# Layer 0 experts of a two-layer metaformer: bias tables loaded with the norm, three weight blocks fetched between the scatters

## The chip, the cores and the metric

One Trainium2 chip; the kernel is one program on its 8 NeuronCores. Cores 0 to 3 work on image 0 and cores 4 to 7 on image 1; each of the four makes one share of the output rows, and all four do the whole of layer 0 for their image. No core waits for another. The time is that of the slowest core, in device microseconds; a kernel's time is the median of its runs. The cores share the chip's memories and their bandwidth.

## The reference

Two images of 256 channels and 48 x 48 points pass two layers. Each layer is a residual convolution or attention part and a residual mixture of experts. The part that matters here is the mixture of layer 0, for N = 2304 tokens of 256 channels, 8 experts, hidden size 1024:

```python
t = t + _L0_ffn_ref(_ln_t(t), Wr, br, ln_g, ln_b, W1, b1, W2, b2)
# in _L0_ffn_ref, with xt the tokens:
probs = softmax(xt @ Wr + br);  top_p, top_idx = top_k(probs, 2)
weights = top_p / top_p.sum()
xn = (xt - mean) * rsqrt(var + eps)
xe = xn * ln_g[e] + ln_b[e]
h = gelu(xe @ W1[e] + b1[e]);  y = h @ W2[e] + b2[e]
out = weights[0] * y[top_idx[0]] + weights[1] * y[top_idx[1]]
```

`ln_g[e]` is folded into the first weights, and `ln_b[e] @ W1[e]` joins `b1[e]` as a bias: for that bias the raw `W1` is needed once more.

## The kernel before, in words

The program is a series of blocks. In a block every engine has its own list of instructions and waits on semaphores; between two blocks all engines meet, and SP clears the semaphores of the block before. What one block issues may be waited for in a later one only if its semaphore isn't among those cleared, that is if it was not made by `core.sem`.

In layer 0 the attention block also casts the expert weights to two half-precision parts and writes them to DRAM (`w_scratch`, 2 MB per expert, ordered so that an indirect transfer with one row number per partition fetches an expert's block of 16 KB for each of 128 partitions). After `project_out` come the blocks of the mixture:

- `layer_norm` (L133 on) normalises the tokens to `xh` and `xl`. All four compute engines work; SP has nothing to do in it here.
- `route` (L1294 on) makes the choices `hots` and weights `comb`, most of it one DVE operation after another.
- `dispatch` (L1374 on) sorts the tokens. PE sums the choices to ranks (L1437, L1440) and transposes 18 tiles of 128 tokens (L1450); ACT copies each from PSUM to `rows` (L1469), four PSUM buffers deep; DVE makes the slot of every token from the ranks (L1488 to L1501); POOL writes each tile's rows to `x_sorted` in DRAM with two indirect scatters of 128 KB (L1531), one for each choice. Beside this the bias is made: SP loads `b1`, `ln_b` and the eight raw `W1` tables of 1 MB (L1414 to L1417); DVE puts `ln_b` into zero-padded columns `shift_cols` (L1502 to L1505); PE multiplies them with `raw` in four runs of 16 products (`shifted_bias`, L1419 to L1431) after all its transposes; ACT copies each run (L1472, two PSUM buffers deep); PE turns the result by 32 small products (L1461); and DVE adds `b1`, and picks each slot tile's bias (L1519 to L1523). Between slots and bias DVE makes `slot_weight` (L1506 to L1508), and `w_row`, the rows of `w_scratch` that each of 25 slot tiles needs (L1510 to L1515). POOL's last instruction waits for all scatters.
- `sorted_experts` (L1536 on) runs over 25 tiles of 256 slots. POOL fetches each tile's weights by an indirect gather (L1573) into a ring `w` of three blocks of 2 MB; the first three are issued at the block's start, and each later one when the tile three before has its output. SP loads the tile's rows from `x_sorted` (L1581, 256 KB, ring of four). PE transposes them (L1606), DVE casts them (L1667), PE makes the hidden products (L128 to L130) and the output products (L1631 to L1633).
- `add_tokens` (L1863 on) gathers each token's two results (POOL, L1899, 36 indirect gathers in a ring), DVE weighs and adds them (L1938, L1940), PE turns them, and DVE adds them to the stream `x_cm` (L1946).

Each list is written out by hand and each engine goes through it in order; nothing plans it.

Of the kernel before, what the change touches and what calls it, by code (L numbers as in the profile page):

```python
# [31 lines left out]
CT = C // P  # L32
HEADS, HD = 8, 32
# [8 lines left out]
E = 8  # L42
# [18 lines left out]
WHOLE = Span(N, P)  # L61
# [9 lines left out]
W_RUN = C * HIDDEN // P  # L71


class Core:
# [55 lines left out]
    return pe.matmul(out, w_lo, x_hi, start=False, stop=last)  # L130


def layer_norm(core, src, hi, lo, norm_const, eps_tile, span=WHOLE, whole=None, add_back=False, again=None, fetch=(), weights=()):  # L133

# [7 lines left out]
    nc = core.nc  # L142
# [3 lines left out]
    with ExitStack() as ctx:  # L146
# [21 lines left out]
        @block.sync  # L168
        def _(sp):
            for (source, _, _), stage, ready in zip(weights, stages, staged):  # L170
                sp.dma_start(stage[:], source).then_inc(ready, 16)
            for buffer, source in fetch:
                sp.dma_start(buffer[:], source).then_inc(fetched, 16)
            if fetch:
                sp.wait_ge(fetched, 16 * len(fetch))

# [1194 lines left out]
            then(dve.tensor_tensor(comb[:], prob[:], wide(rest), ALU.mult))  # L1371


def dispatch(core, xh, xl, hots, comb, w1, b1, ln_b, consts, ident, ident16, x_sorted, slot, slot_weight, w_row, tile_bias):  # L1374

# [3 lines left out]
    MT = HIDDEN // P  # L1379
    tri, all_ones, limits, tile_index, before, own_row, expert_number = consts  # L1380

    SIDE = P // HD
    RUNS = E // SIDE * 2
    with ExitStack() as ctx:
        rows = core.sb(ctx, "rows", [P, TT, 2 * C], F16)
        chosen = core.sb(ctx, "chosen", [P, TT + 1, E], F16)
# [11 lines left out]
        raw = core.sb(ctx, "raw", [P, E, CT, HIDDEN])  # L1398
# [7 lines left out]
        raw_in = [core.sem("raw_in") for _ in range(E // SIDE)]  # L1406
        turned, rows_ready, chosen_ready, ranked, step, slot_ready = (
            core.sem(n) for n in ("turned", "rows_ready", "chosen_ready", "ranked", "step", "slot_ready"))
        scattered = core.sem("scattered")
        block = ctx.enter_context(core.block())  # L1410

        @block.sync
        def _(sp):
            sp.dma_start(b1_all[:], b1).then_inc(small_in, 16)  # L1414
            sp.dma_start(shift[:], ln_b).then_inc(small_in, 16)
            for e in range(E):
                sp.dma_start(raw[:, e], w1[e].rearrange("(k p) h -> p k h", p=P)).then_inc(raw_in[e // SIDE], 16)  # L1417

        @block.tensor  # L1419
        def _(pe):  # L1420
            def shifted_bias(run):

                four, half = divmod(run, 2)
                pe.wait_ge(raw_in[four], 16 * SIDE)
                if run >= 2:

                    pe.wait_ge(rows_taken, run - 1)
                for k in range(CT):
                    for e in range(SIDE):
                        mm = pe.matmul(row_ps[e * HD:(e + 1) * HD, run % 2], shift_cols[:, four * SIDE + e, k],  # L1430
                                       raw[:, four * SIDE + e, k, half * 512:(half + 1) * 512], start=k == 0, stop=k == CT - 1)  # L1431
                mm.then_inc(rows_made, 1)
# [10 lines left out]
            for t in range(TT):  # L1443
# [5 lines left out]
                        col = part * C + k * P  # L1449
                        mm = pe.matmul(x_ps[:, t % 4, col:col + P], x[:, k, t * P:(t + 1) * P], ident16[:], start=True, stop=True)  # L1450
                mm.then_inc(turned, 1)
            pe.wait_ge(cols_set, 1)
            for run in range(RUNS):
                shifted_bias(run)

            pe.wait_ge(rows_taken, RUNS)
            for m in range(MT):
# [7 lines left out]
        @block.scalar  # L1465
        def _(act):
            for t in range(TT):
                act.wait_ge(turned, t + 1)
                act.activation(rows[:, t], x_ps[:, t % 4], ACT.Copy).then_inc(rows_ready, 1)  # L1469
            for run in range(RUNS):  # L1470
                act.wait_ge(rows_made, run + 1)
                act.activation(shift_rows[:, run], row_ps[:, run % 2], ACT.Copy).then_inc(rows_taken, 1)  # L1472

        @block.vector
        def _(dve):
            count = 0

            def then(ins):

                nonlocal count  # L1480
                count += 1
                ins.then_inc(step, 1)
                dve.wait_ge(step, count)

            dve.memset(chosen[:, TT], 0.0).then_inc(chosen_ready, 1)
            dve.tensor_tensor(chosen[:, 0:TT], hots[0][:], hots[1][:], ALU.add).then_inc(chosen_ready, 1)
            dve.wait_ge(ranked, 1)
            then(dve.tensor_copy(counts[:], rank_ps[:, TT * E:(TT + 1) * E]))  # L1488

# [9 lines left out]
                then(dve.tensor_tensor(picked[:], place[:], hots[s][:], ALU.mult))  # L1499
                then(dve.tensor_reduce(slot32[:, s], picked[:], AX.X, ALU.add))  # L1500
            dve.tensor_copy(slot[:], slot32[:]).then_inc(slot_ready, 1)  # L1501
            dve.memset(shift_cols[:], 0.0).then_inc(cols_zero, 1)  # L1502
            dve.wait_ge(small_in, 32)
            dve.wait_ge(cols_zero, 1)
            dve.tensor_copy(shift_cols[:, :, :, 0], shift[:]).then_inc(cols_set, 1)  # L1505
            for s in range(2):  # L1506
                then(dve.tensor_tensor(picked[:], comb[:], hots[s][:], ALU.mult))
                then(dve.tensor_reduce(slot_weight[:, s], picked[:], AX.X, ALU.add))  # L1508

            then(dve.tensor_tensor(begun[:], tile_index.unsqueeze(2).broadcast_to([P, TILES, E]),  # L1510
                                   first[:].unsqueeze(1).broadcast_to([P, TILES, E]), ALU.is_ge))
            then(dve.tensor_reduce(owner[:], begun[:], AX.X, ALU.add))
            then(dve.scalar_tensor_tensor(out=row32[:], in0=owner[:], scalar=float(P), in1=own_row.broadcast_to([P, TILES]),
                                          op0=ALU.mult, op1=ALU.add))
            then(dve.tensor_copy(w_row[:], row32[:]))  # L1515
            then(dve.tensor_tensor(begun[:], owner[:].unsqueeze(2).broadcast_to([P, TILES, E]),
                                   expert_number.unsqueeze(1).broadcast_to([P, TILES, E]), ALU.is_equal))
            dve.wait_ge(bias_made, 1)
# [6 lines left out]
        @block.gpsimd  # L1525
        def _(pool):
            pool.wait_ge(slot_ready, 1)
            for t in range(TT):
                pool.wait_ge(rows_ready, t + 1)
                for s in range(2):  # L1530
                    pool.indirect_dma_start(x_sorted, bass.IndirectOffsetOnAxis(ap=slot[:, s, t:t + 1], axis=0),  # L1531
                                            rows[:, t], None).then_inc(scattered, 16)
            pool.wait_ge(scattered, 16 * 2 * TT)


def sorted_experts(core, x_sorted, w_dram, w_row, tile_bias, ident16, y_sorted):  # L1536

    nc = core.nc
    MT = HIDDEN // P
    HR, W_RING, ROW_RING = 4, 3, 4  # L1540
    with ExitStack() as ctx:
        w = core.sb(ctx, "w", [P, W_RING, 4 * W_RUN], F16)
# [13 lines left out]
        w_in = [core.sem("w_in") for _ in range(W_RING)]  # L1556
        block = ctx.enter_context(core.block())

        def w1(ring, part, k, m):
# [400 lines left out]
def metaformer(nc, ins, out):  # L1960

    with ExitStack() as keep:
# [83 lines left out]
        with ExitStack() as ctx:  # L2046
            comb = core.sb(ctx, "comb", [P, TT, E])
            hots = [core.sb(ctx, "hot", [P, TT, E]) for _ in range(2)]
            slot, slot_weight = core.sb(ctx, "slot", [P, 2, TT], I32), core.sb(ctx, "slot_weight", [P, 2, TT])
            w_row = core.sb(ctx, "w_row", [P, TILES], I32)  # L2050
            tile_bias = core.sb(ctx, "tile_bias", [P, TILES, HIDDEN // P])
            with ExitStack() as inner:
                xh, xl = core.sb(inner, "xh", [P, CT, T], F16), core.sb(inner, "xl", [P, CT, T], F16)
                second_norm = core.sb(inner, "second_norm", [P, TT])
                layer_norm(core, x_cm, xh, xl, norm_const, eps5, again=(second_norm, 1e-5, eps_squared))
                core.end_phase()
                route(core, xh, xl, wr0, small["br"][:], comb, iota, hots=hots, factor=second_norm)
                core.end_phase()
                dispatch(core, xh, xl, hots, comb, ins["L0_ffn_W1"], ins["L0_ffn_b1"], ins["L0_ffn_ln_b"], sort_const, ident, ident16, x_sorted, slot, slot_weight, w_row, tile_bias)
                core.end_phase()  # L2060
            sorted_experts(core, x_sorted, w_dram, w_row, tile_bias, ident16, y_sorted)
# [151 lines left out]
```

## Time and profile before

| what | us |
|---|---|
| median of 3 runs | 1624.65 (1617.97 to 1625.21) |
| the profiled execution | 1626.6 |
| its span on the slowest core (7) | 1624.8 |
| spans of cores 0 to 3 | 1589.0, 1585.9, 1595.8, 1582.4 |
| spans of cores 4 to 7 | 1613.3, 1617.4, 1614.8, 1624.8 |
| on core 7: `layer_norm` of the mixture | 723 to 749 |
| `route` | 749 to 761 |
| `dispatch` | 761 to 839 |
| `sorted_experts` | 840 to 1148 |

The profile is one execution; core 7 is shown if nothing else is said. Times in it count from the first instruction. PE is TensorE's matmul, PEld its weight load, DVE is VectorE, ACT ScalarE, POOL GpSimd, SP SyncE; a name with a q is the engine's sequencer. A matmul's end is modelled. An entry "[idle before <- releaser]" says how long the engine had been idle and what ended that by the semaphore events; "issue" means that nothing in the profile accounts for it, and "remote" that the release came from no operation recorded for this core.

### The profile page before, as it was taken

The page shows a single profiled execution, that of the slowest core. Times are in us where ns is not written, and L with a number is a line of the kernel's source. Part 1 is how long each engine was busy: PE and PEld are TensorE (multiplying, and loading weights), DVE is VectorE, ACT ScalarE, POOL GpSimd, SP SyncE. Part 2 cuts the span into 40 slices and gives each one's busy share as a digit, 9 for nine tenths or more (in the row PEclk, how much of TensorE's full clock was granted, in tenths as well). Part 3 has the DMA queues.
Part 4 walks back from the last instruction along what each step waited for, and adds up shares of the span by engine and source line. Part 5 has one row for each costly group of instructions (what it writes and reads, how often), then busy time and mean ns, then how long its engine had stood idle before and what let it go on. Part 6 is the DMA issues. An engine that isn't in the chain of part 4 may idle for free. (4 is left out here: it accounts for less than half of the span.)

```text
span 1624.8 us, 50572 instructions; the slowest of 8 cores (1582.4 to 1624.8 us)
## 1 busy us (share of the span) xinstructions
PE 1318.4 (81%) x22415; PEld 982.9 (60%) x22415; DVE 932.1 (57%) x1624; ACT 834.6 (51%) x1332; POOL 687.3 (42%) x507
## 2 busy tenths in 40 slices
PE   4868999999999999966227999999547359788788
PEld 3524666767666666635016888888435248686556
DVE  4457878878888878336013444444147526455458
ACT  3313878888788887814004556555106325454234
POOL 3042357666556676732700000000543599700144
PEclk9967999999999999985558999999768779999969
DMA  3366131132132122001724666665222492521021
GB/s 108 117 176 208 46 103 60 60 101 75 60 94 81 60 85 86 29 0 50 275 81 165 209 247 233 228 253 195 77 62 82 123 180 55 120 70 36 1 80 41
DMA packets 90562, 179.22 MB, mean 110 GB/s; under 512 B 9112, under 2 KB 73224, under 8 KB 84840
## 3 DMA queue, kind: packets, MB, share of 16 engines
q1 hardware_dynamic: 83288, 114.12, 24.6%
q0 software_dynamic: 7056, 61.87, 10.7%
q8 instruction: 176, 2.88, 0.7%
q14 instruction: 42, 0.34, 0.1%
HBM read 128.16 MB, written 47.78 MB: 108 GB/s over the span
## 5 line engine op out<-in xcount | busy, mean ns | idle before, releaser
L880 DVE TENSOR_REDUCE part_max<-m_ps 128x1 f32<-128x512 f32 (+1 forms) x720 | 422.9, 630 | 98.3 <-PE m_ps L707 94.9
L853 ACT ACTIVATE prob<-s_ps 128x1024 f32<-128x1024 f32 x324 | 329.0, 1023 | 97.3 <-PE s_ps L726 94.6
L707 PE MATMUL m_ps<-ks,qs 96*32 96x512 f16 (+1 forms) x2880 | 264.8, 372 | 16.3 <-DMA ks<-qk_scratch 12.6
L960 POOL TENSOR_TENSOR prob<-prob 128x1024 f32<-128x1024 f32 x72 | 171.2, 2377 | 224.0 <-ACT prob L853 224.0
L726 PE MATMUL s_ps<-qs,ks 128*32 128x256 f16 x5184 | 218.4, 274 | 12.3 <-ACT prob L853 6.3
L738 PE MATMUL acc_ps<-prob,vs 128*32 128x256 f32 x2592 | 217.8, 381 | 4.9 <-ACT taken_sb L791 3.1
L726 PEld LDWEIGHTS s_ps<-qs,ks 128*32 128x32 f16 x5184 | 157.7, 97 | 72.9 <-ACT prob L853 14.4
L1102 PE MATMUL s_ps<-qs,ks 124*32 124x192 f16 x3520 | 134.7, 255 | 55.0 <-DMA ks<-qk_scratch 28.0
L1181 DVE TENSOR_SCALAR kept<-s_ps 128x768 f32<-128x768 f32 x110 | 105.2, 957 | 107.8 <-PE s_ps L1102 107.8
L1653 ACT ACTIVATE h<-h_ps,tile_bias 128x256 f32<-128x256 f32 x200 | 92.0, 460 | 130.6 <-PE h_ps L130 130.5
L1160 ACT ACTIVATE kept<-s_ps 128x768 f32<-128x768 f32 x110 | 89.3, 812 | 131.7 <-PE s_ps L1102 131.7
L1102 PEld LDWEIGHTS s_ps<-qs,ks 124*32 124x32 f16 x3520 | 110.3, 100 | 69.3 <-issue 56.7
L1573 POOL DMA_INDIRECT w<-w_scratch,w_row x25 | 23.5, 939 | 286.8 <-PE y_ps L1633 256.6
L1116 PE MATMUL acc_ps<-kept,vs 128*32 128x192 f32 x1760 | 132.6, 338 | 8.1 <-issue 5.0
L707 PEld LDWEIGHTS m_ps<-ks,qs 96*32 96x32 f16 x2880 | 98.0, 97 | 59.4 <-DVE part_max L880 28.0
L1682 DVE TENSOR_TENSOR hl<-h,hh 128x256 f16<-128x256 f32 x200 | 85.0, 425 | 79.0 <-ACT hh L1658 79.0
L738 PEld LDWEIGHTS acc_ps<-prob,vs 128*32 128x32 f32 x2592 | 90.5, 109 | 58.4 <-ACT taken_sb L791 10.2
L745 PE MATMUL acc_ps<-prob,ones 128*32 128x256 f32 x1440 | 120.2, 379 | 0.0
L128 PE MATMUL h_ps<-x,w 128*128 128x256 f16 x400 | 109.9, 275 | 0.0
L129 PE MATMUL h_ps<-x,w 128*128 128x256 f16 x400 | 109.9, 275 | 0.0
L130 PE MATMUL h_ps<-x,w 128*128 128x256 f16 x400 | 109.8, 275 | 0.0
L1631 PE MATMUL y_ps<-w,hh 128*128 128x256 f16 x400 | 109.0, 273 | 0.0
(263 smaller groups left out, 2621.5 us busy)
## 6 DMA issues: line engine op xcount, KB each, us to landing
raw<-in_L_ffn_W SPq DMA_DIRECT2D x24, 1024.0 KB, 9.0
w_scratch<-parts SPq DMA_DIRECT2D x16, 1024.0 KB, 5.0
ks<-in_penalties SPq DMA_DIRECT2D x18, 504.0 KB
ks<-qk_scratch SPq DMA_DIRECT2D x12, 576.0 KB, 10.5
x_sorted<-zero SPq DMA_DIRECT2D x5, 1280.0 KB, 12.5
rows<-x_sorted SPq DMA_DIRECT2D x25, 256.0 KB, 10.2
y_sorted<-y SPq DMA_DIRECT2D x25, 256.0 KB, 4.3
v_scratch<-v_tok SPq DMA_DIRECT2D x12, 384.0 KB, 2.6
```

The source lines that it names most:

```text
L128: pe.matmul(out, w_hi, x_hi, start=first, stop=False)
L129: pe.matmul(out, w_hi, x_lo, start=False, stop=False)
L130: return pe.matmul(out, w_lo, x_hi, start=False, stop=last)
L707: mm = pe.matmul(m_ps[quarter * HD:(quarter + 1) * HD, n % BANKS, 0:size], qs[unit % Q_RING][0:3 * HD, h, first:first + HD], ks[unit // Q_ ...
L726: mm = pe.matmul(s_ps[i % 2][quarter * HD:(quarter + 1) * HD, h], ks[unit // Q_UNITS][:, h, first:first + HD], qs[unit % Q_RING][:, h], st ...
L738: mm = pe.matmul(acc_ps[h * HD:(h + 1) * HD, 0:QB], vs[unit // Q_UNITS][:, kt, h * HD:(h + 1) * HD], prob[:, i % PROBS, h], start=kt == 0, ...
L745: mm = pe.matmul(acc_ps[h * HD:(h + 1) * HD, QB:2 * QB], ones[:], prob[:, i % PROBS, h], start=False, stop=False)
L853: act.activation(prob[:, i % PROBS], s_ps[i % 2][:], ACT.Exp, scale=SCALE).then_inc(weighed, 1)
L880: dve.tensor_reduce(part_max[:, b, h * Q_TILES + tile, run:run + 1], m_ps[:, n % BANKS, 0:KEY_RUNS[run][1]], AX.X, ALU.max).then_inc(item_ ...
L960: pool.tensor_tensor(prob2[:, pair % 2], prob[:, i % PROBS], prob[:, (i + 1) % PROBS], ALU.add).then_inc(paired, 1)
L1102: mm = pe.matmul(out.rearrange("p (b t) -> p b t", b=OWN_ROWS // BAND), ks[p % 2][:, h, key:key + CELL], queries_of(qs[g][:, h], block), s ...
L1116: mm = pe.matmul(acc_ps[h * HD:(h + 1) * HD, p % 2, 0:QUERIES], vs[g][:, row * CELLS + col, h * HD:(h + 1) * HD], kept[:, n % KEPT, h], st ...
```

## The change

`raw`, its semaphores, `w` and `w_in` are made outside the blocks that use them, so that their transfers can be begun in one block and waited for in another.

- SP issues the eight `raw` loads in `layer_norm`, not in `dispatch` (argument `begun`).
- In `dispatch` DVE sets `shift_cols` before it waits for the ranks, and makes `w_row` before `slot_weight`, with a semaphore for it.
- PE makes the four bias runs after the transposes of tiles 5, 9, 13 and 17, and ACT's copies stand there too.
- POOL fetches the weight blocks of slot tiles 0, 1 and 2 after the scatters of tiles 3, 8 and 13. `sorted_experts` starts its gathers with the fourth.

```diff
@@ layer_norm, SP
+            for buffer, source, arrived in begun:
+                sp.dma_start(buffer, source).then_inc(arrived, 16)
@@ dispatch, SP
-            for e in range(E):
-                sp.dma_start(raw[:, e], w1[e].rearrange("(k p) h -> p k h", p=P)).then_inc(raw_in[e // SIDE], 16)
@@ dispatch, PE
+    RUN_TILES, W_TILES = (5, 9, 13, 17), (3, 8, 13)
...
             def shifted_bias(run):
...
+                pe.wait_ge(cols_set, 1)
                 pe.wait_ge(raw_in[four], 16 * SIDE)
...
                 mm.then_inc(turned, 1)
-            pe.wait_ge(cols_set, 1)
-            for run in range(RUNS):
-                shifted_bias(run)
+                if t in RUN_TILES:
+                    shifted_bias(RUN_TILES.index(t))
@@ dispatch, ACT
                 act.activation(rows[:, t], x_ps[:, t % 4], ACT.Copy).then_inc(rows_ready, 1)
-            for run in range(RUNS):
-                act.wait_ge(rows_made, run + 1)
-                act.activation(shift_rows[:, run], row_ps[:, run % 2], ACT.Copy).then_inc(rows_taken, 1)
+                if t in RUN_TILES:
+                    run = RUN_TILES.index(t)
+                    act.wait_ge(rows_made, run + 1)
+                    act.activation(shift_rows[:, run], row_ps[:, run % 2], ACT.Copy).then_inc(rows_taken, 1)
@@ dispatch, DVE
             dve.tensor_tensor(chosen[:, 0:TT], hots[0][:], hots[1][:], ALU.add).then_inc(chosen_ready, 1)
+            dve.memset(shift_cols[:], 0.0).then_inc(cols_zero, 1)
+            dve.wait_ge(small_in, 32)
+            dve.wait_ge(cols_zero, 1)
+            dve.tensor_copy(shift_cols[:, :, :, 0], shift[:]).then_inc(cols_set, 1)
             dve.wait_ge(ranked, 1)
...
             dve.tensor_copy(slot[:], slot32[:]).then_inc(slot_ready, 1)
-            dve.memset(shift_cols[:], 0.0).then_inc(cols_zero, 1)
-            dve.wait_ge(small_in, 32)
-            dve.wait_ge(cols_zero, 1)
-            dve.tensor_copy(shift_cols[:, :, :, 0], shift[:]).then_inc(cols_set, 1)
...
-            then(dve.tensor_copy(w_row[:], row32[:]))
+            dve.tensor_copy(w_row[:], row32[:]).then_inc(w_row_ready, 1)
@@ dispatch, POOL
                     pool.indirect_dma_start(x_sorted, bass.IndirectOffsetOnAxis(ap=slot[:, s, t:t + 1], axis=0),
                                             rows[:, t], None).then_inc(scattered, 16)
+                if t in W_TILES:
+                    j = W_TILES.index(t)
+                    pool.wait_ge(w_row_ready, 1)
+                    pool.indirect_dma_start(w[:, j], None, w_dram, bass.IndirectOffsetOnAxis(ap=w_row[:, j:j + 1], axis=0)
+                                            ).then_inc(w_in[j], 16)
@@ sorted_experts, POOL
-            for j in range(TILES):
-                if j >= W_RING:
-
-                    pool.wait_ge(y_made, HALVES * (j - W_RING + 1))
+            for j in range(W_RING, TILES):
+                pool.wait_ge(y_made, HALVES * (j - W_RING + 1))
@@ metaformer
+            w = core.sb(ctx, "w", [P, W_RING, 4 * W_RUN], F16)
+            w_in = [nc.alloc_semaphore(name=f"w_in_ring{n}") for n in range(W_RING)]
             with ExitStack() as inner:
+                raw = core.sb(inner, "raw", [P, E, CT, HIDDEN])
+                raw_in = [nc.alloc_semaphore(name=f"raw_in{n}") for n in range(E // SIDE)]
...
-                layer_norm(core, x_cm, xh, xl, norm_const, eps5, again=(second_norm, 1e-5, eps_squared))
+                layer_norm(core, x_cm, xh, xl, norm_const, eps5, again=(second_norm, 1e-5, eps_squared), begun=[
+                    (raw[:, e], ins["L0_ffn_W1"][e].rearrange("(k p) h -> p k h", p=P), raw_in[e // SIDE]) for e in range(E)])
```

## Rows read from the trace of the kernel before

**Rows 1.** The cores: span and mean granted TensorE clock of each.

```profile
core 0: 1589.0 us, clock 0.902
...
core 4: 1613.3 us, clock 0.891
core 5: 1617.4 us, clock 0.894
...
core 7: 1624.8 us, clock 0.896
```

**Rows 2.** Timeline of core 7, `dispatch`: start, duration, engine, line, operation, [idle before, releaser].

```profile
762.20 12.98 SPq L1417 DMA_DIRECT2D raw<-in_L_ffn_W  x8
...
783.22 6.54 PE L1430 MATMUL row_ps<-raw,shift_cols 128*32 128x512 f32 x32 [12.24 <-DMA raw<-in_L_ffn_W]
...
803.73 0.60 ACT L1472 ACTIVATE shift_rows<-row_ps 128x512 f32<-128x512 f32 x1 [29.09 <-remote]
...
820.54 1.08 ACT L1472 ACTIVATE shift_rows<-row_ps 128x512 f32<-128x512 f32 x2 [16.21 <-remote]
...
825.63 6.99 PE L1461 MATMUL bias_ps<-ident,shift_rows 128*128 128x4 f32 x32 [0.71 <-ACT shift_rows L1472]
832.72 0.23 DVE L1519 TENSOR_TENSOR bias_all<-bias_ps,b_all 128x64 f32<-128x64 f32 x1 [62.80 <-PE bias_ps L1461]
...
837.39 1.82 DVE L1523 TENSOR_REDUCE tile_bias<-bias_parts 128x200 f32<-128x1600 f32 x1
```

**Rows 3.** Timeline of core 7: the ranks' copy, POOL's first and last scatter, the next stage's first loads.

```profile
763.12 0.17 DVE L1488 COPY counts<-rank_ps 128x8 f32<-128x8 f32 x1 [1.56 <-PE rank_ps L1440]
...
766.54 1.16 POOL L1531 DMA_INDIRECT x_sorted<-rows,slot  x1 [20.39 <-DVE slot L1501]
...
809.79 0.96 POOL L1531 DMA_INDIRECT x_sorted<-rows,slot  x1 [0.27 <-issue]
...
840.39 0.97 POOL L1573 DMA_INDIRECT w<-w_scratch,w_row  x1 [29.64 <-POOLq L88]
841.01 3.27 SPq L1581 DMA_DIRECT2D rows<-x_sorted  x4
```

**Rows 4.** Timeline of core 7, first tile of `sorted_experts`.

```profile
857.35 1.03 PE L1606 MATMUL x_ps<-ident,rows 128*128 128x128 f16 x8 [24.74 <-DMA rows<-x_sorted]
858.42 1.23 DVE L1667 CAST x<-x_ps 128x1024 f16<-128x1024 f32 x1 [19.21 <-PE x_ps L1606]
...
863.89 0.42 PE L128 MATMUL h_ps<-x,w 128*128 128x256 f16 x1
```

**Rows 5.** Core 7 by stretches: PE, PEld, DVE, ACT, POOL busy, clock, DMA share, GB/s.

```profile
723.00:749.00 26.00, 20.11 (x84) 16.39 (x84) 18.09 (x28) 13.32 (x26) 12.64 (x10) 0.66 0.00 1
785.00:800.00 15.00, 4.76 (x28) 1.05 (x20) 0.00 (x0) 0.00 (x0) 11.57 (x13) 0.61 0.98 360
841.00:863.00 22.00, 1.03 (x8) 0.77 (x8) 1.23 (x1) 0.00 (x0) 2.26 (x3) 0.50 0.90 330
```

**Rows 6.** ACT's waits in core 6, then core 0: total us, times, longest.

```profile
ACT shift_rows L1472 <- remote: 43.8, 2, 31.0
...
ACT shift_rows L1472 <- PE row_ps L1430: 29.2, 4, 16.0
```

**Rows 7.** Timeline of core 7, `add_tokens`: POOL's last gather of a series, DVE's wait.

```profile
1190.60 0.95 POOL L1899 DMA_INDIRECT picked<-y_sorted,slot  x1 [0.27 <-issue]
1197.91 0.96 DVE L1946 TENSOR_TENSOR x_cm<-t_ps,x_cm 128x768 f32<-128x768 f32 x1 [12.09 <-remote]
```

**Rows 8.** Queues of core 7 in 735:740, then 785:790: packets, MB, share of 16 engines.

```profile
q8 instruction: 1, 0.02, 1.4%
...
q8 instruction: 1, 0.02, 2.3%
```

**Rows 9.** DMA issues by line, whole span: engine, count, KB each, median us to landing.

```profile
y_sorted<-y SPq DMA_DIRECT2D x25, 256.0 KB, 4.3
...
shift<-in_L_ffn_ln_b SPq DMA_DIRECT2D x1, 8.0 KB, 3.5
```

More of the change, by code:

```diff
@@ L71 @@
 W_RUN = C * HIDDEN // P
+W_RING = 3
+SIDE = P // HD
 class Core:
@@ L130, in split_matmul, with layer_norm @@
     return pe.matmul(out, w_lo, x_hi, start=False, stop=last)
-def layer_norm(core, src, hi, lo, norm_const, eps_tile, span=WHOLE, whole=None, add_back=False, again=None, fetch=(), weights=()):
+def layer_norm(core, src, hi, lo, norm_const, eps_tile, span=WHOLE, whole=None, add_back=False, again=None, fetch=(), weights=(), begun=()):
     nc = core.nc
@@ L1371, in _, with dispatch @@
             then(dve.tensor_tensor(comb[:], prob[:], wide(rest), ALU.mult))
-def dispatch(core, xh, xl, hots, comb, w1, b1, ln_b, consts, ident, ident16, x_sorted, slot, slot_weight, w_row, tile_bias):
+def dispatch(core, xh, xl, hots, comb, raw, raw_in, b1, ln_b, consts, ident, ident16, x_sorted, slot, slot_weight, w_row, tile_bias, w, w_in, w_dram):
     nc = core.nc
@@ L1380, in dispatch @@
     tri, all_ones, limits, tile_index, before, own_row, expert_number = consts
-    SIDE = P // HD
     RUNS = E // SIDE * 2
+    RUN_TILES, W_TILES = (5, 9, 13, 17), (3, 8, 13)
     with ExitStack() as ctx:
@@ L1397, in dispatch @@
         bias_ps = core.ps(ctx, "bias_ps", [P, 512])
-        raw = core.sb(ctx, "raw", [P, E, CT, HIDDEN])
         shift_cols = core.sb(ctx, "shift_cols", [P, E, CT, HD])
@@ L1405, in dispatch @@
             core.sem(n) for n in ("small_in", "bias_made", "cols_zero", "cols_set", "rows_made", "rows_taken"))
-        raw_in = [core.sem("raw_in") for _ in range(E // SIDE)]
-        turned, rows_ready, chosen_ready, ranked, step, slot_ready = (
-            core.sem(n) for n in ("turned", "rows_ready", "chosen_ready", "ranked", "step", "slot_ready"))
+        turned, rows_ready, chosen_ready, ranked, step, slot_ready, w_row_ready = (
+            core.sem(n) for n in ("turned", "rows_ready", "chosen_ready", "ranked", "step", "slot_ready", "w_row_ready"))
         scattered = core.sem("scattered")
@@ L1501, in _ @@
             dve.tensor_copy(slot[:], slot32[:]).then_inc(slot_ready, 1)
-            dve.memset(shift_cols[:], 0.0).then_inc(cols_zero, 1)
-            dve.wait_ge(small_in, 32)
-            dve.wait_ge(cols_zero, 1)
-            dve.tensor_copy(shift_cols[:, :, :, 0], shift[:]).then_inc(cols_set, 1)
-            for s in range(2):
-                then(dve.tensor_tensor(picked[:], comb[:], hots[s][:], ALU.mult))
-                then(dve.tensor_reduce(slot_weight[:, s], picked[:], AX.X, ALU.add))
             then(dve.tensor_tensor(begun[:], tile_index.unsqueeze(2).broadcast_to([P, TILES, E]),
@@ L1514, in _ @@
                                           op0=ALU.mult, op1=ALU.add))
-            then(dve.tensor_copy(w_row[:], row32[:]))
+            dve.tensor_copy(w_row[:], row32[:]).then_inc(w_row_ready, 1)
+            for s in range(2):
+                then(dve.tensor_tensor(picked[:], comb[:], hots[s][:], ALU.mult))
+                then(dve.tensor_reduce(slot_weight[:, s], picked[:], AX.X, ALU.add))
             then(dve.tensor_tensor(begun[:], owner[:].unsqueeze(2).broadcast_to([P, TILES, E]),
@@ L1532, in _, with sorted_experts @@
                                             rows[:, t], None).then_inc(scattered, 16)
+                if t in W_TILES:
[3 more added lines that the diff above has]
+                                            ).then_inc(w_in[j], 16)
             pool.wait_ge(scattered, 16 * 2 * TT)
-def sorted_experts(core, x_sorted, w_dram, w_row, tile_bias, ident16, y_sorted):
+def sorted_experts(core, x_sorted, w, w_in, w_dram, w_row, tile_bias, ident16, y_sorted):
     nc = core.nc
     MT = HIDDEN // P
-    HR, W_RING, ROW_RING = 4, 3, 4
+    HR, ROW_RING = 4, 4
     with ExitStack() as ctx:
-        w = core.sb(ctx, "w", [P, W_RING, 4 * W_RUN], F16)
         rows = core.sb(ctx, "rows", [P, ROW_RING, HALVES, 2 * C], F16)
@@ L1555, in sorted_experts @@
         y_stored = [core.sem("y_stored") for _ in range(2)]
-        w_in = [core.sem("w_in") for _ in range(W_RING)]
         block = ctx.enter_context(core.block())
@@ L2058, in metaformer @@
                 core.end_phase()
-                dispatch(core, xh, xl, hots, comb, ins["L0_ffn_W1"], ins["L0_ffn_b1"], ins["L0_ffn_ln_b"], sort_const, ident, ident16, x_sorted, slot, slot_weight, w_row, tile_bias)
+                dispatch(core, xh, xl, hots, comb, raw, raw_in, ins["L0_ffn_b1"], ins["L0_ffn_ln_b"], sort_const, ident, ident16, x_sorted,
+                         slot, slot_weight, w_row, tile_bias, w, w_in, w_dram)
                 core.end_phase()
-            sorted_experts(core, x_sorted, w_dram, w_row, tile_bias, ident16, y_sorted)
+            sorted_experts(core, x_sorted, w, w_in, w_dram, w_row, tile_bias, ident16, y_sorted)
             core.end_phase()
```

## The prediction

> **What bounds the kernel now.** I read the list of cores first. Core 7 ends last, 36 us after core 0, with about the same clock [rows 1]. No core waits for another, so I follow core 7. The profiled execution took 1626.6 us for a span of 1624.8, so 1.8 us lie around the span; the median of the runs is 1624.65, 2 us lower. I take gains from the trace and subtract them from the median. About 0.5% (8 us) is what a measurement of this kernel can tell from no change.
>
> The timeline of the stage `dispatch` shows what ends it [rows 2]. The eight `raw` loads are issued at 762.2; PE waits 12.2 us for the first half and starts the bias runs at 783.2. The runs are done early, but ACT picks them up late: run 0 at 803.73, run 1 at 820.54. Run 3, 32 bias products (7.0 us) and DVE's last ten operations (832.72 to 839.21) follow in single file. POOL's 36 scatters had been issued by 810.75 [rows 3]. So the bias chain sets the end, some 26 us after the scatters. The next stage starts at 840.4 with three weight gathers and at 841.0 with four `rows` loads. PE turns the first tile only at 857.35 and has its first product at 863.89, 22.9 us after SP's first load [rows 4]. In that stretch the DMA engines are 90% busy at 330 GB/s over 22 us, 7.3 MB [rows 5]: three blocks of 2.1 MB (16 KB in each of 128 partitions) and 1 MB of rows. The rows are small and wait in a crowd made of weights.
>
> **Two waits that no operation explains.** ACT's waits for the runs are put down to "remote", 29.1 and 16.2 us, though PE had ended runs 0 and 1 by 789.8 [rows 2]. Core 6 has the same, 43.8 us in two waits; core 0 has none of it, and its four waits are for PE alone [rows 6]. Cores 4, 5 and 7 look like core 6, and cores 1 to 3 like core 0. It returns in `add_tokens`, where there is no `raw` load: DVE waits for a finished PE product until 1197.91, 6.4 us after POOL's last gather before it was out (1190.60 + 0.95) [rows 7]. In `dispatch` run 1 is taken 9.8 us after POOL's last scatter was out. The common factor is POOL issuing indirect transfers back to back, on cores 4 to 7. In both stages a signal from PE that falls due in the first 4 us of the row of issues arrives at once, and one that falls due 15 or more us in arrives late, the second of them only when the row is over. ACT's or DVE's signals to PE are prompt. This is an observation, not a mechanism that I can name, but it prices the change.
>
> **Part by part, core 7.**
> 1. *`raw` begun with the norm.* Eight SP issues (13.0 us of SP's queue [rows 2]) move to 723, where SP has nothing else. 8.4 MB at the 360 GB/s of the crowded stretch [rows 5] take 23 us, so they land by about 748 and `dispatch` (761) finds them there. Cost in the norm: between 0 and 23 us, if everything stood still; DVE, ACT, PE and POOL work in SBUF and PSUM there and DMA moves 1 GB/s [rows 5], so I take 0. What rests on it is the fetching of PE's instructions, one block in the norm: it occupied 1.4% of sixteen engines over 5 us (1.1 us of one engine) in the idle norm and 2.3% (1.8 us) in the crowded stretch [rows 8]. That says 1 us at most. Gain: PE's wait for `raw` goes.
> The Trainium skill (Runtime: NRT & Kernel Launch, Instruction fetch mechanics) says that a taken branch out of the resident pages forces a DMA fetch before execution goes on. By that rule block changes under the `raw` loads would stall; the trace agrees that fetches are DMA packets, and shows them longer by 0.7 us only. By the rule at its worst the sum would lose the rival "norm" below.
> 2. *The zero-padded columns set ahead of the ranks.* DVE now waits for `small_in` before it copies `counts`. The second small load is issued at 761.73 and takes 3.5 us [rows 9], so 765.2, and 0.3 for the copy; `counts` stood at 763.12 [rows 3]. Behind that wait are all slot operations, and POOL waits for them: the first scatter moves from 766.54 to 768.9, +2.4 us. Bounds 0 to 3. The four operations for `w_row` that DVE does next finish long before POOL wants them, after eight scatters.
> 3. *Three weight gathers between the scatters.* POOL has 39 issues instead of 36; the pitch of issues is 1.23 us (766.54 to 809.79 in 35 steps, less the long first [rows 3]), so +3.7 us. POOL's last issue is out at 810.75 + 2.4 + 3.7 = 816.9. Their 6.3 MB take 18 us of DMA at 360 GB/s in a stage that now lacks 8.4 MB, and the last has eight scatters (10 us) behind it on the queue, for its own 6 us: the scatters' landing stays as it is. With 3.5 us from issue to landing the end of the scatters is 815.9 + 3.5 = 819.4.
> 4. *PE's runs among the transposes.* Run 0 can start at 765.8, when the columns are set; each run is 16 products, 1.8 us at the full clock and 3.3 at half (32 took 6.54 [rows 2]), and ACT's copy 0.6. The last of 18 tiles was ready at 774.7; four runs with their copies make that 784 to 790 at the latest. POOL wants it 37 issues after 768.9, at 814, so all of it is hidden as long as PE's signals come. The bias products (7.0) then end between 791 and 797 at the latest, and DVE's 6.5 us are hidden too.
> 5. *First tile of `sorted_experts`.* The rows load alone. A 256 KB transfer on SP's queue lands in 4.3 us when it has room [rows 9]; then a turn (1.0), DVE's cast (1.2), the second turn (0.8) and 0.3 between them: 7.7 us instead of 22.9 [rows 4], gain 15.2. Bounds: 3.5 us landing gives 16, and 9 us gives 10.5. The three blocks are there. From the fourth on nothing changes.
>
> If every signal came in time, the stage would end at 819.4 and SP start 1.8 us later (839.21 to 841.01), at 821.2: 19.8 us less. With the 15.2 of step 5 that is 35 us, 1590.
>
> **What is late next.** Step 4's condition is the weak one. The row of issues starts at 768.9; the last run's signal falls due up to 15 to 21 us in, `bias_made` up to 22 to 28 us in, where the trace delivers PE's signals late, the last at the end of the row plus 6.4 to 9.8 us [rows 2, 3, 7]. That gives DVE `bias_made` at 823.3 to 826.7, the end of the stage at 829.8 to 833.2, SP at 831.6 to 835.0, 6.0 to 9.4 us less than now. With 15.2: 21 to 25 us. **Forecast 1602 us** (1600 to 1604), -1.4%. The other cores with the defect are 7 to 12 us shorter now and gain much the same; cores 0 to 3 gain mostly step 5 and don't count.
>
> **The rivals.**
> - *All signals in time:* 1590. For it: without `raw` the stage is far less crowded, and the signals fall due earlier. Against: `add_tokens` is uncrowded and has the waits. 0.2.
> - *Run 3 (or the last tiles) is the one held back:* ACT's 0.6 and PE's 7.0 then stand behind the end of the row too, another 7.8 us: 1608 to 1612. For it: ACT is held for each tile and each run now, which pushes the later signals deeper into the row. 0.22.
> - *Norm:* PE's fetch waits for the whole of `raw`, up to 23 us given back in the norm: 1613 to 1625. Against: rows 8, and cores 0 to 3 run their 18 transposes beside `raw` without a break. 0.06.
> - *Slower than before:* the tiles themselves. Transposes and runs share one order on PE and on ACT, so a held signal of a run or tile also holds the tiles behind it, and POOL runs dry. Today no tile is later than 8 us into the row. Each dry spell costs some 8 us (6.4 to 9.8 until PE's signals come through). With the second rival's tail the stage ends about where it ends now (839), and only the 15.2 of step 5 are left; it decides from the second dry spell on, and three (24 us) give 1633. 0.05; nothing happens for other reasons: 0.02.
>
> **How the numbers follow.** The likeliest case (0.45) gives 1602, and its own range is 1598 to 1606 with the bounds of steps 2 and 5. The first two rivals stretch the range to 1588 and 1612, which leaves out a little under 0.2. Faster by over 0.5% is all below 1616.5: the likeliest case and the first two rivals, 0.87 less a little for what I can't see, 0.86; the norm rival falls mostly within 0.5%, 0.07; slower 0.07.
>
> **What would show it.** In the profile after: `raw` issued near 723 and the norm still 26 us long; `counts` 2.4 us later against the ranks; POOL's 39 issues unbroken at 1.23; `rows<-x_ps` all done within 20 us; on cores 4 to 7 a wait of DVE for `bias_ps` that ends 6 to 10 us after POOL's last issue, put down to "remote", and on cores 0 to 3 none; the first product some 8 us after SP's first `rows` load. Gaps in POOL's row of issues, or a norm of 40 us, would prove the forecast wrong; a bias finished mid-stage on core 7 would prove the first rival.

## The result, and the profile after

The changed kernel takes 1607.64 us (median of 16 runs, 13 of them between 1598.5 and 1615.9), the kernel before 1626.2 us beside it. The ratio is 0.988, 95% interval 0.985 to 0.990: 1.2% faster. In some runs one die runs at a lower clock and the time is longer; medians here are of all runs, and the ratios leave such runs out. The profiled execution took 1608.03 us for a span of 1606.2.

**Cores** of the changed kernel: span, mean granted TensorE clock.

```profile
core 0: 1595.9 us, clock 0.902
core 1: 1590.4 us, clock 0.903
core 2: 1606.2 us, clock 0.899
core 3: 1600.1 us, clock 0.894
core 4: 1575.4 us, clock 0.910
core 5: 1578.9 us, clock 0.899
core 6: 1581.6 us, clock 0.897
core 7: 1572.6 us, clock 0.907
```

The long die has changed sides: cores 0 to 3 are now the long ones, where it was 4 to 7 [rows 1]. The change need not have moved it: the side differs between series of runs of the kernel before too (see what stays open). Core 2 sets the time. **Timeline of core 2**, from the loads to the first product of `sorted_experts`:

```profile
720.86 9.22 SPq L177 DMA_DIRECT2D raw<-in_L_ffn_W  x8
...
761.34 0.18 DVE L1491 COPY shift_cols<-shift 128x16 f32<-128x16 f32 x1 [2.48 <-DMA shift<-in_L_ffn_ln_b]
761.42 0.16 DVE L1493 COPY counts<-rank_ps 128x8 f32<-128x8 f32 x1
...
764.84 1.16 POOL L1532 DMA_INDIRECT x_sorted<-rows,slot  x1 [25.10 <-DVE slot L1506]
...
776.45 0.60 ACT L1473 ACTIVATE shift_rows<-row_ps 128x512 f32<-128x512 f32 x1 [4.97 <-remote]
...
793.28 0.60 ACT L1469 ACTIVATE rows<-x_ps 128x512 f16<-128x512 f32 x1 [6.26 <-remote]
...
813.29 0.96 POOL L1532 DMA_INDIRECT x_sorted<-rows,slot  x1 [0.30 <-issue]
821.99 0.60 ACT L1473 ACTIVATE shift_rows<-row_ps 128x512 f32<-128x512 f32 x1 [28.11 <-remote]
...
822.64 6.99 PE L1461 MATMUL bias_ps<-ident,shift_rows 128*128 128x4 f32 x32 [45.17 <-ACT shift_rows L1473]
829.74 0.22 DVE L1520 TENSOR_TENSOR bias_all<-bias_ps,b_all 128x64 f32<-128x64 f32 x1 [62.46 <-PE bias_ps L1461]
...
837.97 1.93 SPq L1583 DMA_DIRECT2D rows<-x_sorted  x4
840.72 1.03 PE L1608 MATMUL x_ps<-ident,rows 128*128 128x128 f16 x8 [11.09 <-DMA rows<-x_sorted]
...
843.97 0.42 PE L130 MATMUL h_ps<-x,w 128*128 128x256 f16 x1
```

How to read it: at 822.64 PE had been idle for 45.17 us, since 777.47. So all transposes and all four runs were finished by 777.47. ACT copied the last tiles and run 3 only as their signals arrived, run 3 at 821.99: 44.5 us late, 7.7 us after POOL's last issue was out (813.29 + 0.96). Then 7.0 us of bias products and DVE's last operations follow, as before [rows 2]. The first tile now takes 6.0 us from SP's load (837.97) to the first product (843.97), where it took 22.9 [rows 4].

**Timeline of core 5**, on the other die, the same program:

```profile
760.94 0.16 DVE L1493 COPY counts<-rank_ps 128x8 f32<-128x8 f32 x1
...
774.72 4.17 PE L1461 MATMUL bias_ps<-ident,shift_rows 128*128 128x4 f32 x32 [0.72 <-ACT shift_rows L1473]
778.99 0.23 DVE L1520 TENSOR_TENSOR bias_all<-bias_ps,b_all 128x64 f32<-128x64 f32 x1 [12.13 <-PE bias_ps L1461]
...
811.99 0.96 POOL L1532 DMA_INDIRECT x_sorted<-rows,slot  x1 [0.27 <-issue]
...
819.33 1.90 SPq L1583 DMA_DIRECT2D rows<-x_sorted  x4
```

Here the bias is done 18 us after `counts`, and the end of the scatters alone lets SP start, 7.3 us after the last issue began. `counts` stand 0.5 us apart on the two cores, their last issues 1.3 us, and SP's loads 18.6 us: some 17 us are what the held signals cost core 2.

**The account.** From POOL's first operation of the norm to the first product the slowest core took 140.5 us before (core 7, 723.37 to 863.89) and takes 123.3 now (core 2, 720.65 to 843.97): 17.2 less. Core 2 came to the norm 2.7 us sooner than core 7 did, and behind the first product 762.2 us stand instead of 760.9. 17.2 + 2.7 - 1.3 is the 18.6 us between the spans. Nearly all of the 17.2 is the first tile's, 22.9 us before and 6.0 now. From the norm's first operation to SP's load the slowest core took 117.6 us before and takes 117.3 now: on this core `dispatch` ends no sooner.

**One thing went wrong that is not a held signal.** Core 2's router products, all with their data there, stopped behind the 101st of 108: the next one started 3.18 us after it. PE's groups of 743 to 750 us, and the queues in 745.8 to 749.2:

```profile
L1326 PE MATMUL l_ps<-wr,xh 128*128 128x8 f16 x36 | 3.1, 168 | 3.0 <-issue 3.0
```

```profile
q1 hardware_dynamic: 221, 0.82, 59.5%
q8 instruction: 1, 0.02, 1.8%
```

The one packet of instructions of that time lies in the pause, beside the end of the `raw` loads on q1. In the kernel before, four cores pause at the same product, for 0.66 to 1.28 us, with no packet on any queue in the pause.

### The profile page after: what moved, and what is told of

The parts are those of the page before. It is cut to its first block and busy times, and to the rows that moved or that the text cites. A ratio compares the mean times of both kernels' runs of the same rounds, so it can differ in the third digit from the quotient of the medians.

```text
span 1606.2 us, 50569 instructions; the slowest of 8 cores (1572.6 to 1606.2 us)
## 1 busy us (share of the span) xinstructions
PE 1316.6 (82%) x22415; PEld 983.5 (61%) x22415; DVE 931.1 (58%) x1624; ACT 834.5 (52%) x1332; POOL 687.7 (43%) x507
```

## The experiments

All are made from the changed kernel, unless said otherwise. The first three take the change apart.

**raw_early**: `raw` with the norm and the columns ahead of the ranks stay; the runs go back behind the transposes and the gathers back into `sorted_experts`.

```diff
-                if t in W_TILES:
-                    j = W_TILES.index(t)
...
-            for j in range(W_RING, TILES):
+            for j in range(TILES):
```

> The raw tables are begun with the norm and the columns are set early; the four bias runs stand after all transposes, and the three weight gathers stay in sorted_experts. Held-signal theory: PE's wait for raw goes, runs 0 to 3 fall due about 4 to 15 us into POOL's row of scatters, so on the four cores of one die the last of them or bias_made still comes 6 to 10 us after POOL's last issue: a stage end 3 to 10 us earlier than before, the first tile as slow as before (22 to 24 us from SP's first rows load to the first product); 0 to 10 us gained, 1616 to 1626. Rival (raw itself was the bound, nothing is held): the stage ends 2 us after the scatters on all cores, 20 us gained, 1606.

Measured: 1633.67 us (all ten runs; 1626.5 for the seven that the ratio goes by), ratio 1.003 (0.999 to 1.007): nothing. Its core 2:

```profile
800.03 0.60 ACT L1472 ACTIVATE shift_rows<-row_ps 128x512 f32<-128x512 f32 x1 [20.30 <-remote]
817.52 0.60 ACT L1472 ACTIVATE shift_rows<-row_ps 128x512 f32<-128x512 f32 x1 [16.89 <-remote]
...
825.27 0.22 DVE L1519 TENSOR_TENSOR bias_all<-bias_ps,b_all 128x64 f32<-128x64 f32 x1 [57.42 <-PE bias_ps L1461]
```

Cores 4 to 7 have bias_all at 773.7 to 778.5, cores 0 to 3 at 825.3 to 829.8. The early loads let the bias be done early, but only on the die whose signals come; on the other it waits for the row as before. What comes last there is a run and not `bias_made`, on all four cores, 5.5 to 9.6 us after POOL's last issue was out; PE's 7.0 us of products stand behind it, and the 3 to 10 us of an earlier end that were expected are not there. On the slowest core (3) norm to first product is 140.2 us, against 140.5 before.

**w_between**: only the three gathers are moved; `raw` is loaded in `dispatch`, and the runs stand behind the transposes.

```diff
+            for e in range(E):
+                sp.dma_start(raw[:, e], w1[e].rearrange("(k p) h -> p k h", p=P)).then_inc(raw_in[e // SIDE], 16)
```

> Only the three weight gathers are between the scatters; raw is loaded in dispatch as before and the runs stand last. Theory: the first tile gains its 15 us (first product about 8 us after SP's first rows load), the stage itself ends no earlier, and 15 MB of raw and weights with the scatters crowd the DMA engines for 6 MB / 0.35 = 18 us longer, most of it before the bias chain is through: 1608 to 1618. Rival (the crowd moves into dispatch and holds raw up): raw's second half lands up to 18 us later and the stage ends later by that: 1624 to 1632.

Measured: 1616.71 us, ratio 0.994 (0.989 to 1.000), within the first theory's 1608 to 1618. The first product comes 6.1 us after SP's load on core 2, so step 5's gain is all there; the bias comes at 827 to 842 on cores 0 to 3 and at 805 to 824 on cores 4 to 7, with the `raw` loads and three more gathers in one stage. On the slowest core (1) the norm's start to SP's load is 125.0 us, 7.4 more than in the kernel before, and the first tile 16.8 less. So about half of the whole gain is the gathers' alone, as far as an interval of 0 to 1.1% can say. The early `raw`, worth nothing by itself, takes the 7 us back (117.3 us in the changed kernel) once the gathers stand between the scatters.

**runs_last**: the changed kernel with the runs behind the transposes.

```diff
-                if t in RUN_TILES:
-                    shifted_bias(RUN_TILES.index(t))
+            for run in range(RUNS):
+                shifted_bias(run)
```

> The changed kernel with PE's bias runs and ACT's copies after all 18 transposes again. Theory: a run among the transposes only exposes more signals to the holding; with the transposes first, no tile is ever late, so POOL has no gap; the last run or bias_made is held as in the changed kernel: the same time within 5 us, 1603 to 1610, and no core with a wait of POOL for rows. Rival (interleaving is what brings the bias under the scatters): 8 us or more slower than the changed kernel.

Measured: 1609.65 us, ratio 0.989 (0.983 to 0.995), as the changed kernel and within the 1603 to 1610 of the theory. Interleaving brings nothing that shows. It also takes something: in the changed kernel POOL runs dry once on core 1 (8.47 us) and once on core 3 (8.70 us), where a held run kept tiles behind it; in the trace of this kernel it never does. The signal held last is a run's on cores 0, 1 and 3, and `bias_made` on core 2 alone.

The next three ask what holds the signals.

**pool_waits**: POOL waits for the bias before its first scatter.

```diff
+            pool.wait_ge(bias_made, 1)
```

> The changed kernel, but POOL waits for bias_made before its first scatter, so no indirect transfer is issued while PE signals ACT and DVE. If POOL's row of issues is what holds PE's signals: no wait put down to remote for rows, shift_rows or bias_all on any of the 8 cores, bias_made some 20 us after the ranks on all of them, and the two dies within 5 us of each other at the end of dispatch. Rival (one die's signals are late by themselves, or through the DMA traffic of raw): the remote waits stay on one die.

Measured: 1609.17 us (one run). Timeline of its core 2:

```profile
772.05 0.22 DVE L1520 TENSOR_TENSOR bias_all<-bias_ps,b_all 128x64 f32<-128x64 f32 x1 [11.19 <-PE bias_ps L1461]
...
772.81 1.16 POOL L1533 DMA_INDIRECT x_sorted<-rows,slot  x1 [36.04 <-PEq L90]
```

No core has a remote wait in `dispatch`; DVE waits 11.1 to 12.4 us for the bias on all eight, and the dies are even (1593.9 to 1607.4 and 1586.9 to 1605.2). All scatters start 14 to 16 us later than they could, and the time of this one run is that of the changed kernel: as far as one run says, waiting for the bias costs about what its held signals cost. The rival is out: in the same series the kernel before has one long die (cores 0 to 3), and here neither die has a late signal, though `raw` is loaded as in the changed kernel.

**paced** and **paced_light**: runs_last with a memset of POOL's between two scatters, 1400 elements a partition (1.2 us), then 400.

```diff
+                    if 2 * t + s:
+                        pool.wait_ge(paced, 2 * t + s)
+                    pool.memset(idle[:], 0.0).then_inc(paced, 1)
```

> The runs-last kernel with a memset of 1400 elements (about 1.2 us) between POOL's scatters, so that the pitch of issues is about 2.5 us instead of 1.23. If it is the density of POOL's issues that holds PE's signals: remote waits of under 3 us on all cores, bias made within 20 us of the ranks on all, a row of issues of 95 us and about 1640. If any issue holds them, however sparse: waits to remote of 5 us or more remain on one die.

> As `paced` (pitch of the issues 2.5 us, no held signal), with the memset that stands between two scatters cut to 400 elements a partition, about 0.35 us instead of 1.2: the pitch should be 1.6 to 1.7 us and the row 60 to 64 us long. If it is the density of the issues that holds PE's signals, in proportion, waits put down to remote come back on one die, but shorter than the 30 to 60 us of the unpaced rows, a few us each; if any pause between two issues lets the signals through, there is none on any core and bias_all follows counts by 18 to 20 us everywhere. In both cases the row ends 12 to 15 us later than in the changed kernel: 1608 to 1620.

Measured: 1632.97 us for `paced` (one run) with a row of 89 us; 1607.93 us for paced_light's profiled execution (the other of its two runs took 1699.89), with a row of 60 us. Core 2 of each, `paced` first:

```profile
782.96 0.23 DVE L1520 TENSOR_TENSOR bias_all<-bias_ps,b_all 128x64 f32<-128x64 f32 x1 [13.09 <-PE bias_ps L1462]
...
854.68 0.97 POOL L1532 DMA_INDIRECT x_sorted<-rows,slot  x1 [0.17 <-issue]
```

```profile
775.06 0.23 DVE L1520 TENSOR_TENSOR bias_all<-bias_ps,b_all 128x64 f32<-128x64 f32 x1 [13.75 <-PE bias_ps L1462]
```

Neither has a remote wait on any core. The expectation that the hold would return in proportion at the closer pitch is refuted: a break of POOL's at 1.6 us from issue to issue is enough, and at 1.26 us with nothing between the signals are held. Whether it is the pause or the memset in it that lets the signals through is not told apart.

**ping_pe** and **ping_act**: runs_last with 40 exchanges of a small tile between PE and DVE, then between ACT and DVE, during the row of issues.

```diff
+            for n in range(PINGS):
+                if n:
+                    pe.wait_ge(back, n)
+                pe.matmul(bias_ps[:, 256:264], ident[:], ident[:, 0:8], start=True, stop=True).then_inc(there, 1)
```

> Ahead of the four runs PE and DVE exchange 40 signals (a product of 8 columns, a copy of 8 elements), in the middle of POOL's row of issues. Theory (signals of PE are held while POOL issues): on the four cores of one die some exchanges take 5 to 30 us, on the other die each takes under 1.5 us, 40 in under 45 us.

> The same 40 exchanges between ACT and DVE. Theory: only PE's signals are held, so all 40 go at 0.5 to 1 us each on all 8 cores, under 35 us in all. Rival (every signal to ACT or DVE is held on that die): exchanges of 5 to 30 us there too.

Waits of DVE (765 to 860 us) in ping_pe, core 7, then core 0; total us, times, longest:

```profile
DVE ping_out L1528 <- remote: 38.6, 8, 6.4
DVE ping_out L1528 <- PE bias_ps L1459: 26.2, 30, 2.1
```

```profile
DVE ping_out L1528 <- PE bias_ps L1459: 24.0, 35, 0.7
```

In ping_act, DVE's waits on core 7, then ACT's on core 4 (760 to 830 us):

```profile
DVE ping_out L1527 <- ACT ping_in L1476: 27.6, 25, 3.3
```

```profile
ACT shift_rows L1479 <- remote: 31.0, 2, 29.4
```

PE's signal is held on its way to DVE as it is to ACT, up to 7.2 us each (core 4), on one die alone: 61 to 72 us for the 40 exchanges on cores 4 to 7, 32 to 33 on cores 0 to 3. The bias comes 81 to 95 us after `counts` on cores 4 to 7 and 52 to 55 on cores 0 to 3.

ACT's exchanges with DVE are not held for long, but they aren't untouched, and the expectation of 40 undisturbed ones fails. Two of DVE's copies in ping_act, core 7:

```profile
777.10 0.17 DVE L1527 COPY ping_out<-ping_in 128x8 f32<-128x8 f32 x1 [0.28 <-issue]
...
798.33 0.17 DVE L1527 COPY ping_out<-ping_in 128x8 f32<-128x8 f32 x1 [1.28 <-ACT ping_in L1476]
```

Up to 15 us into the row an exchange takes 0.45 us there; from then on it takes 1.46 to 1.71. All 40 take 40.3, 34.7 and 32.4 us on cores 7, 5 and 6, 20.5 on core 4, which was through sooner, and 18.5 to 19.2 on cores 0 to 3. (The 3.3 us above is DVE's wait for the first one.) So on that die the signals of all three engines are late under the row: those of ACT and DVE by about 1 us for an exchange, and PE's by so much that ACT waits up to 29.4 us for a run in the same row. The times of the two kernels (1637.23 and 1635.79) hold the exchanges and are not compared.

The last two get the bias out of the way.

**bias_route**: the small loads are begun with the norm, three of the four runs are made in `route` behind the router's products, the last one and the bias products behind the transposes.

```diff
+            if bias:
+                pe.wait_ge(bias["cols_set"], 2)
+                for run in range(EARLY_RUNS):
+                    shifted_bias(pe, run, bias)
```

> The changed kernel with three of the four bias runs and their copies in route, where PE and ACT are idle under DVE's chain; the columns are set there and the small loads begun with the norm; the last run and the bias products follow the transposes. Held-signal theory: run 3's signal now falls due 3 to 6 us into POOL's row of issues and comes with 0 to 3 us delay, and bias_made is the only late one, released before the row ends on most cores; the stage ends 6 us after POOL's last issue on all 8 cores, counts are ready 2 us earlier: 1588 to 1596, 12 to 20 us below the changed kernel. Rival (the held signal is simply the last one, whatever its due time): bias_made comes 6 to 10 us after POOL's last issue: 1600 to 1606. Route may end up to 4 us later by PE's runs.

Measured: 1604.48 us, ratio 0.987 (0.983 to 0.991): 3 us under the changed kernel, not told apart from it. The 1588 to 1596 of the theory are missed and the rival's 1600 to 1606 came. One signal too many was left in the row. Core 7:

```profile
781.21 0.60 ACT L1477 ACTIVATE shift_rows<-row_ps 128x512 f32<-128x512 f32 x1 [9.74 <-remote]
...
822.19 0.23 DVE L1520 TENSOR_TENSOR bias_all<-bias_ps,b_all 128x64 f32<-128x64 f32 x1 [54.81 <-remote]
```

The products started at 781.86 and took 7.0 us; their signal came 33 us later, 9.3 us after POOL's last issue was out. Core 5 is the same (8.8 us); cores 4 and 6 got it in mid-row, 21 and 29 us after the first scatter.

**all_early**: bias_route with all four runs in `route`, and the bias products right behind tile 3.

```diff
-EARLY_RUNS = 3
+EARLY_RUNS = 4
...
+                if t == 3:
+                    pe.wait_ge(rows_taken, RUNS)
```

> All four runs stand in `route`, between the router's products and the ranks, and the 32 bias products right behind tile 3 of `dispatch`; nothing else differs from bias_route. In bias_route the clean cores had bias_made 14 us after `counts` and DVE's wait for it ended 8 to 10 us after it began; here PE's 7.0 us of products start some 2 us after `counts`, so bias_made falls due 5 to 7 us into POOL's row of issues. Theory 1 (a signal of PE that falls due in the first few us of the row passes, a later one is held): on all eight cores bias_all starts between 768 and 778, no core has a wait of over 8 us for it, and the end of the row alone sets the stage: last scatter's start + 7.3 us + 6 us to the first product, worst core (counts near 764) at about 829 to 831, 13 us ahead of the worst core of the changed kernel (843.97): 1594 to 1600. Rival (how far into the row does not matter, the die's signals are held from the first issue on): four cores of one die have bias_all 15 to 60 us late as in bias_route, and the time is the same 1600 to 1606. A fourth run ahead of the ranks may push counts by up to 1.5 us; that is in both ranges.

Measured: **1596.64 us** (6 runs, 1591.5 to 1606.4), ratio 0.982 (0.978 to 0.986); the changed kernel has 0.988 (0.985 to 0.990) and 11 us more. The two were measured in different series; by the ratios the difference is some 9 us, with intervals that just meet. Its slowest core, 3:

```profile
763.00 0.17 DVE L1488 COPY counts<-rank_ps 128x8 f32<-128x8 f32 x1 [1.00 <-PE rank_ps L1446]
...
763.71 4.40 PE L1464 MATMUL bias_ps<-ident,shift_rows 128*128 128x4 f32 x32
...
768.96 0.23 DVE L1515 TENSOR_TENSOR bias_all<-bias_ps,b_all 128x64 f32<-128x64 f32 x1
...
805.78 0.60 ACT L1472 ACTIVATE rows<-x_ps 128x512 f16<-128x512 f32 x1 [10.98 <-remote]
...
813.75 0.96 POOL L1527 DMA_INDIRECT x_sorted<-rows,slot  x1 [0.27 <-issue]
823.43 1.90 SPq L1578 DMA_DIRECT2D rows<-x_sorted  x4
829.59 0.42 PE L130 MATMUL h_ps<-x,w 128*128 128x256 f16 x1
```

`bias_all` has no wait at all on any of the eight cores. Its signal fell due at 768.1, 1.7 us after the first scatter, sooner than the 5 to 7 us expected: how far into the row a signal still passes is not tested by this. The tiles behind it are still held (10.98 us for the last one), but no tile is so late that POOL, which wants it at its turn, runs dry, but for 1.2 us on core 1; both dies are even now (medians 1587.6 and 1581.4 us). The first theory's number, 1594 to 1600, holds, and the rival, with four cores 15 to 60 us late, is out. Norm to first product is 104.7 us on the slowest core, 18.6 less than in the changed kernel. Two cores show the price of the early loads: the router's products pause 4.6 us on core 0 and 3.4 us on core 5.

## Why the prediction was right, and where it was not

**The forecast** said 1602 us, 1588 to 1612, faster. The time lies in the range, 5.6 us above the number, just outside the likeliest case's own 1598 to 1606 and just under the 1608 to 1612 of the second rival. The profile explains that: the two cases are there side by side, core by core. Part of it is luck: on the slowest core SP's load came 0.3 us sooner after the norm's start, where the sum had 6.0 to 9.4, and the rest of the gain was the first tile's 16.9 and 2.7 us by which core 2 came to the norm sooner than core 7 had.

- *Which wait ends last.* Right: PE's signals under POOL's issues, on one die, come when the row is over. Without that observation the sum would have been 1590.
- *Which of the signals.* Here the likeliest case fell, on the core that counts. It took runs 0 to 3 as delivered in mid-row and only `bias_made` as held, 6.4 to 9.8 us behind the row: cores 0, 1 and 3 are like that, less late (bias_all 5.7, 0 and 3.2 us after the last issue was out). On core 2 run 3 was held, the second rival word for word: 7.7 us behind the row, then ACT and 7.0 us of PE. In runs_last, with the same time, three cores of four are like core 2, and in raw_early all four. With eight cores of which the slowest counts, a case that hits one core in four sets the time, and the chance should have gone by that: 0.22 was too little.
- *Step 1, the norm.* Right for the norm: from its first operation to the router's first product it takes 22.5 to 27.9 us on the eight cores, as before (22.5 to 27.2), with DMA at 0.91 (core 2 by stretches: PE, PEld, DVE, ACT and POOL busy, clock, DMA share, GB/s; the row stands below this point). Wrong by a term behind it: PE's fetch in `route` was priced at 1 us at most, and the pause went to 3.2 us on core 2, up to 2.5 more than the 0.7 us that this core had before. The Trainium skill (Runtime: NRT & Kernel Launch, Instruction fetch mechanics) says that a branch out of the resident pages forces a DMA fetch before execution goes on. The trace agrees in part: the one packet lies in the pause, but the pause stands in a straight list, behind 101 products and 2.7 us after the first of them, and not at the branch. PE did not stand behind the whole of `raw`, which would have been the rival "norm".

```profile
721.00:747.00 26.00, 19.42 (x185) 15.27 (x185) 16.91 (x28) 14.22 (x27) 12.30 (x10) 0.72 0.91 310
```

- *Step 2.* The wait is there, 1.27 to 2.59 us for `shift` on the eight cores, but it takes the place of the 1.56 us that DVE waited for the ranks before [rows 3]. From DVE's last operation on the choices to `counts` it is 2.2 to 3.5 us, 1.9 before: 0.3 to 1.6 later, not 2.4, within the bounds of 0 to 3.
- *Step 3.* Right in POOL's part: 39 issues without a break at 1.26 us pitch on core 2, 48.5 us from first to last; 1.23 on cores 1 and 3, with one dry spell each. Low on the end: SP starts 7.3 us after the last issue began on the cores without a hold, 5.3 forecast (3.5 for the landing and 1.8). On no core of the long die did it matter.
- *Step 4.* Right where signals come (core 5: done 18 us after `counts`, all hidden). On core 2 PE was done at 777.5, sooner than forecast, and it brought nothing. That the runs among the transposes matter was not shown: runs_last has the same time.
- *Step 5.* 6.0 us instead of 7.7: the rows landed in 2.7 us, not 4.3. The gain is 16.9 us, forecast 15.2.
- *"Cores 0 to 3 don't count."* Wrong. I took the die with the defect as fixed; it is the other one here, and cores 0 to 3 set the time.
- *The slower rival.* Its mechanism exists: one dry spell of 8.5 and 8.7 us on cores 1 and 3, as priced at 8. It was to decide from the second on one core.

**What stays open.** Why one die has it and not the other. The side does not follow the kernel: it follows the series of runs, each of which ran on one chip. Medians of the kernel before, cores 0 to 3 and 4 to 7: 1614.7 and 1588.6 us in the series of raw_early, w_between, runs_last and pool_waits; 1591.9 and 1618.8 in that of bias_route, both ping kernels and paced; 1617.9 and 1591.9 in that of all_early and paced_light. The kernels that have the hold have it on the same side as the kernel before beside them. Whether that is a property of the chip is not shown. Nor is it known where the signal waits, or why PE's waits so much longer than ACT's. Shown is what it depends on: POOL issuing without a break, and PE as the sender of the signals that come tens of us late.

## What to carry to other kernels

A wait that no operation explains is worth pricing even when its mechanism is unknown; then ask for every signal that a change moves whether it falls due inside the stretch in which such signals are late. Take what others wait for out of that stretch, or put it into its first microseconds: here that gave another 9 to 11 us on top of the change's 19. And where the slowest of eight cores is the metric, the forecast is the tail of the cores, not the typical one.

## What the runs showed of the hardware

- PE's completion signals are held on the cores of one die, up to 44.5 us, while POOL issues indirect transfers at 1.23 or 1.26 us pitch without a break, to ACT and to DVE alike. They pass with a memset between two issues that makes the pitch 1.6 us, and before the row.
- On that die the exchanges of ACT and DVE slow down in the same row from 0.45 to 1.46 us each.
- Which die it is changed between series of runs, for the same kernel.
- The first signals pass and the later ones wait longer: ACT's waits on core 2 are 5.0 us in the twelfth microsecond of the row, 1.9, 2.5, 3.8 and then 6.3 us up to the 29th, and then to the end of the row.
- PE pauses on some cores behind the same product of a straight list: 0.7 to 1.6 us on an idle DMA (1.55 the longest, core 6 of all_early), 3.2, 3.4 and 4.6 us beside the early loads, with a packet of instructions in the pause.
- Two separate halves can be worth 0 (ratio 0.999 to 1.007) and 0.6% (0.989 to 1.000), and both together 1.2% (0.985 to 0.990).
